# Loading x one row later and moving three weight splits, in a fused attention and mixture-of-experts kernel

**Profile.** One profiled execution on the slowest core, in us unless ns is written; L12 is line 12 of the kernel. 1 busy time (PEld: TensorE's weight loads), 2 busy tenths in 40 slices (PEclk: granted clock), 3 DMA queues, 4 the chain that ended last, 5 costly groups with the idle time before them and its releaser, 6 DMA issues. The chain is left out here.

```text
span 1223.6 us, 21467 instructions
## 1 busy us (share of the span) xinstructions
PE 1151.3 (94%) x5638; PEld 708.2 (58%) x5639; DVE 760.6 (62%) x1255; ACT 509.8 (42%) x936; POOL 787.7 (64%) x523
## 2 busy tenths in 40 slices
PE   6999999999999999999999998959999999999994
PEld 2445545555545555555458987836666666666662
DVE  5677776776767767767765835645545555555553
ACT  2456666666666666656652323421111111111110
POOL 1597887977878878778880177545555555555553
PEclk8899999999999999999989999979999999999998
DMA  6667677677686686775534688634455556667771
GB/s 177 183 164 211 189 183 208 183 197 202 183 205 184 178 218 188 195 195 157 162 126 165 229 300 285 221 114 138 154 161 165 168 188 184 211 204 218 216 235 61
DMA packets 116301, 229.49 MB, mean 188 GB/s; under 512 B 19038, under 2 KB 21854, under 8 KB 116256
## 3 DMA queue, kind: packets, MB, share of 16 engines
q1 hardware_dynamic: 84496, 159.30, 44.7%
q0 software_dynamic: 23632, 54.19, 15.0%
q10 hardware_dynamic: 8128, 15.47, 4.2%
HBM read 149.35 MB, written 97.86 MB: 202 GB/s over the span
## 5 line engine op out<-in xcount | busy, mean ns | idle before, releaser
L1277 DVE TENSOR_REDUCE row_max<-bank 128x1 f32<-128x512 f32 x512 | 342.0, 685 | 153.9 <-PE bank L894 151.4
L1130 ACT ACTIVATE probsT<-bank 128x512 f32<-128x512 f32 x512 | 299.7, 596 | 201.8 <-PE bank L906 198.8
L688 POOL TENSOR_TENSOR key_sum<-key_sum,probsT 128x1024 f32<-128x1024 f32 x128 | 302.9, 2396 | 0.0
L894 PE MATMUL bank<-k_stack,q_stack 96*128 96x512 f32 x512 | 278.3, 547 | 8.4 <-DVE row_max L1277 2.9
L684 POOL TENSOR_TENSOR key_sum<-probsT 128x1024 f32<-128x1024 f32 x64 | 152.1, 2388 | 112.2 <-ACT probsT L1130 112.2
L906 PE MATMUL bank<-q_stack,k_stack 99*128 99x512 f32 x512 | 207.6, 406 | 3.5 <-ACT probsT L1130 3.4
L894 PEld LDWEIGHTS bank<-k_stack,q_stack 96*128 96x128 f32 x512 | 98.2, 192 | 168.7 <-DVE row_max L1277 129.6
L1256 ACT ACTIVATE gated<-bank,slot_info 128x256 f32<-128x256 f32 x71 | 33.6, 473 | 319.8 <-PE bank L1045 319.8
L1064 PE MATMUL bank<-down_sb,act_hT 128*128 x284 | 140.2, 616 | 8.1 <-issue 5.3
L753 POOL DMA_INDIRECT out<-partner_rows,slot_info x71 | 73.0, 1028 | 113.0 <-DVE partner_rows L1590 106.6
L1038 PE MATMUL bank<-gate_up_hi,rows_hi 128*128 x284 | 137.9, 486 | 1.6 <-ACT rows_hi L1248 1.6
(11 more groups left out here) (146 smaller groups left out, 1724.0 us busy)
## 6 DMA issues: line engine op xcount, KB each, us to landing
expert_rows_dram<-zero_rows SPq DMA_DIRECT2D x16, 1152.0 KB, 7.2
expert_rows_dram<-rows_out SPq DMA_DIRECT2D x71, 256.0 KB, 3.1
k_stack<-hi_dram SPq DMA_DIRECT2D x60, 256.0 KB, 6.5
q_stack<-hi_dram SPq DMA_DIRECT2D x60, 256.0 KB, 7.1
x_row<-in_x SPq DMA_DIRECT2D x16, 512.0 KB, 3.9
rows_ext_dram<-hid SPq DMA_DIRECT2D x16, 512.0 KB, 5.8
hidT_dram<-hidT SPq DMA_DIRECT2D x16, 512.0 KB, 3.0
tok<-hidT_dram SPq DMA_DIRECT2D x16, 512.0 KB, 4.7
```

The costliest lines, as they stand in the source:

```text
L688: nc.gpsimd.tensor_tensor(total, total, probs(k), ALU.add).then_inc(added, 1)
L894: nc.tensor.matmul(logit_bank[i % 2][:, :], q_stack[par][g][0:K_LOGIT, h, q * P:(q + 1) * P], k_stack[par][g][0:K_LOGIT, h, :], start=True ...
L1130: nc.scalar.activation(probsT[:, j, :], key_bank[j % 2][:, :], ACT.Exp, scale=SCALE).then_inc(probs_ready, 1)
L1277: nc.vector.tensor_reduce(row_max[g][:, i:i + 1], logit_bank[i % 2][:, :], AX.X, ALU.max)\
```

**Old kernel.**

| | before |
|---|---|
| time, median of 3 runs | 1227.21 us (1226.97 to 1231.52) |
| profiled execution: its time / its span | 1225.32 us / 1223.6 us |
| busy over the span: TensorE, VectorE, GpSimd, ScalarE | 94%, 62%, 64%, 42% |
| busy TensorE in 650 to 800 us | 136.3 of 150 us |
| DMA load of tok, issue to landing, min / median / max | 4.3 / 4.7 / 9.6 us |
| store of x plus shared output, median; the last one | 7.0 us; 2.8 us |
| one piece subtracted on VectorE, median; longest | 1.215 us; 3.356 us |
| TensorE idle between the second and the third stage | 12.3 us |

**Reference program.**

```python
def _L0_cond_ref(x, mask, Wq, Wo):              # x: (16, 256, 512)
    q = jnp.transpose(x, (0, 2, 1)) @ Wq.T      # 8 heads; q is also k and v
    scores = scale * jnp.einsum('bhqd,bhkd->bhqk', qh, qh)
    logits = (scores * cmask + (1.0 - cmask) * NEG) * rmask
    ctx = jnp.einsum('bhqk,bhkd->bhqd', jax.nn.softmax(logits, axis=-1), qh)
    return jnp.transpose(ctx @ Wo.T, (0, 2, 1))

def _L0_ffn_ref(hidden_states, router_w, gate_up_w, down_w, shared_gate_w, shared_up_w, shared_down_w):
    x = hidden_states.reshape(-1, Dd)           # 4096 tokens of 512
    shared = jax.nn.silu(x @ shared_gate_w) * (x @ shared_up_w) @ shared_down_w
    top_val, top_idx = jax.lax.top_k(x @ router_w, K)        # E = 8, K = 2
    xin = probs.T[:, :, None] * x[None]         # probs = sigmoid of the chosen
    gate, up = jnp.split(jnp.einsum('etd,edf->etf', xin, gate_up_w), 2, axis=-1)
    expert_out = jnp.einsum('eti,eid->etd', jax.nn.silu(gate) * up, down_w)
    return (shared + expert_out.sum(axis=0)).reshape(Bb, Ss, Dd)

x = x + _L0_ffn_ref(_L0_cond_ref(x, cond_2048, Wq, Wo), ...)
```

**Modification.** SyncE issues each load of x one row later, between the token load and the store of the preceding row; put as one sequence, the token load now stands ahead of the load of x that waits for a store. GpSimd subtracts no pieces any more. In row 13 one piece more (3) is split, in row 14 two (4, 5). Of the four pieces left for the end, VectorE subtracts two ahead of the last `add_x` (before: three) and two behind it (before: two there and two on GpSimd).

```diff
-        EARLY = [c for c in reversed(range(CHUNKS)) if c >= 7]
-        LATE = [c for c in reversed(range(CHUNKS)) if c < 7]
-        BY_POOL = LATE[-2:]
-
-        def early_in(b):
-
-            return EARLY[2 * (b - 9):2 * (b - 8)] if b >= 9 else []
+        SPLIT_IN = {9: (15, 14), 10: (13, 12), 11: (11, 10), 12: (9, 8), 13: (7, 3), 14: (4, 5)}
+        LATE = (6, 2, 1, 0)
+        ORDER = [c for b in SPLIT_IN for c in SPLIT_IN[b]] + list(LATE)
...
             load_x_in(0)
-            load_x_in(1)
             store_hidden(B - 1, [(name, tail(name)) for name in ("tail_hid0", "tail_hid1")])
             load(4)
+            load_x_in(1)
             store(0)
-            load_x_in(2)
...
             for b in range(2, B):
                 if b + 3 < B:
                     load(b + 3)
+                load_x_in(b)
                 store(b - 1)
-                if b + 1 < B:
-                    load_x_in(b + 1)
...
-            for c in BY_POOL:
-                pool.wait_ge(weights_hi_ready, CHUNKS - c)
-                nc.gpsimd.tensor_tensor(weight_chunk(gate_up_lo, c), weight_chunk(gate_up_raw, c),
-                                        weight_chunk(gate_up_hi, c).bitcast(F32), ALU.subtract).then_inc(weights_lo_ready, 1)
             pool.wait_ge(info_loaded, 16)
...
-                for c in early_in(b):
+                for c in SPLIT_IN.get(b, ()):
                     upper_weights(c)
...
-                dve.wait_ge(weights_hi_ready, CHUNKS - c)
+                dve.wait_ge(weights_hi_ready, ORDER.index(c) + 1)
...
-                for c in early_in(b):
+                for c in SPLIT_IN.get(b, ()):
                     lower_expert(c)
-            for c in LATE[:3]:
+            for c in LATE[:2]:
                 lower_expert(c)
             add_x(B - 1)
-            for c in LATE[3:]:
-                if c not in BY_POOL:
-                    lower_expert(c)
+            for c in LATE[2:]:
+                lower_expert(c)
```

More of the change, by code:

```diff
@@ L397, in tiles_in @@
             return (NT + of - 1 - i) // of
-        EARLY = [c for c in reversed(range(CHUNKS)) if c >= 7]
-        LATE = [c for c in reversed(range(CHUNKS)) if c < 7]
-        BY_POOL = LATE[-2:]
-        def early_in(b):
-            return EARLY[2 * (b - 9):2 * (b - 8)] if b >= 9 else []
+        SPLIT_IN = {9: (15, 14), 10: (13, 12), 11: (11, 10), 12: (9, 8), 13: (7, 3), 14: (4, 5)}
+        LATE = (6, 2, 1, 0)
+        ORDER = [c for b in SPLIT_IN for c in SPLIT_IN[b]] + list(LATE)
+        assert sorted(ORDER) == list(range(CHUNKS))
         block = attention.enter_context(nc.Block())
```

**Outcome.** The kernel now needs 1.2% less time.

| | before | after |
|---|---|---|
| time, median (lowest to highest) | 1227.09 us (1226.37 to 1231.52) | 1213.38 us (1211.47 to 1214.83) |
| ratio to before, 95% interval | | 0.9877 [0.9856, 0.9898] |
| profiled execution: its time / its span | 1225.32 / 1223.6 us | 1214.83 / 1213.1 us |
| TensorE idle between the second and the third stage | 12.3 us | 10.6 us |

What follows compares the result with a forecast made beforehand. TensorE was taken to bound the second stage, with waits for the addition of x, and nearly full DMA engines to limit the gain: 1227.2 - 6 (rows) - 3.1 (step) = 1218 us, 8 in 10 between 1213 and 1223 us.

Steps and rivals of the forecast that it cites:

- mechanism: Second stage, 640 to 809 us: the token load leaves SyncE's wait for a store to land and goes out once its buffer is free.
- the cap on the gain of the row loop: 710 to 770 us, weights coming in: with DMA engines 87 to 91% busy, only about 7 us can be saved before they are full.
- 6 us for the row loop: Second stage: gain taken from TensorE's 9.5 us of waits for the addition of x and some clock, held down by the DMA engines.
- Sharing with x: Second stage: the token load no longer shares the DMA engines with a load of x issued just ahead; no size of its own.
- the forecast's 3.1 us: Step to the third stage: 1.1 us from VectorE and 2.0 us from GpSimd, all on the path as TensorE stands idle.
- 1.1 us for the piece less ahead of the last addition of x: Step to the third stage: VectorE subtracts two pieces instead of three first, so the last addition of x starts about 1.1 us earlier.
- 2.0 us for the free GpSimd: Step to the third stage: without GpSimd's subtractions the first gather starts 2.0 us earlier, the last store landing 2.8 us after issue.
- The other side: Second stage: x comes behind tokens on full DMA engines, ten rows lose 1 us more each, some 1234 us; slower by over 0.5%: 0.03.

**Why the kernel got faster by more than forecast.**

The forecast was 9.2 us faster, 1218 us, between 1213 and 1223 us; measured were 13.7 us faster, 1213.4 us against 1227.1 us (ratio 0.9877, with an interval of 0.9856 to 0.9898, which makes 15.1 us). The direction and the mechanism were right. The step that failed is the cap on the gain of the row loop, read from the busy share of the DMA engines: 6 us, where 13.05 us came.

**The main cause.** The kernel works row by row there; "rows 3 to 15" is the time from the silu of row 3 to that of row 15 on ScalarE, and "the step" that from the silu of row 15 to the first tile of the third stage. Before, SyncE issued the token load behind a load of x that waited for a store to land. ScalarE waited 28.0 us for tokens, VectorE's addition of x stood behind them, and TensorE waited 9.5 us for it; its granted clock was 0.66 behind some of the waits (720 to 725 and 740 to 745 us). With the token load ahead of that wait, ScalarE waits 2.3 us and TensorE 0.8 us, and the rows 3 to 15 take 102.9 us instead of 115.9 us. Of this 8.7 us are idle time of TensorE and 4.3 us its busy time, with the mean granted clock at 1.00 instead of 0.97. SyncE's order alone, with the weights untouched, made the kernel 9.3 us faster and shortened those rows by the same 13.05 us.

**The term that was too small: 6 us for the row loop.** The forecast read the busy share of the DMA engines, 0.87 to 0.91, as nearly full, and concluded that of the 60 us from 710 to 770 us only about 7 us could be saved; it took 6 us, though TensorE's waits of 9.5 us and its lowered clock would have allowed more. The engines were not the limit: SyncE's new order alone moved the same bytes, and its rows 3 to 15 took 13.05 us less. In that stretch of the kernel before they worked at about 400 GB/s and fell to 26 to 142 GB/s once a row, a mean of 305 GB/s; after the change they held about 390 GB/s up to 760 us, with TensorE busy throughout, and the share then read 1.06. By rates, the 18.31 MB moved in those 60 us take some 47 us at 390 GB/s (an estimate), so that the cap was about 13 us in that stretch, not 7 us. The five rows from silu(7) to silu(12), which lie in it for the most part, took 54.1 us before and 42.5 us after, 11.6 us less. The Trainium skill warns of just this: "Perfetto Trace Analysis", section "Identifying the Most-Contended Engine", wants DMA judged by the HBM bandwidth that it uses and not by occupancy. The trace agrees: a share of 0.87 went with 315 GB/s and one of 1.06 with 395 GB/s. A copy of 512 KB more in each of eight rows, which no computation used, does not settle it: it lengthened rows 3 to 15 of the kernel before by 11.8 us, as full engines would have it, though they still had their holes (311 GB/s), and those of the changed kernel by 4.8 us only. So the holes were not free room for more traffic: with the copies beside them the loads and stores of the chain landed in 10.1 to 10.7 us instead of 7.1 to 9.7 us.

**Sharing with x: half right.** The forecast also said that the token load would no longer share the engines with a load of x issued just ahead. With the wait kept and only the two loads swapped, tokens landed in 6.3 us instead of 8.8 us and the rows 3 to 15 were 5.5 us shorter, so that sharing did cost time. But in the changed kernel the token load is still issued some 2 us behind a load of x, and lands in 8.1 us. What it gains is lead: it goes out as soon as its buffer is free, 10.4 us before its use, where before it went out 10.2 us after that moment (the tokens of row 12).

**What was not foreseen: a loss of 2.6 to 4.6 us in row 3.** Moving every load of x one row later put that of row 1 half a microsecond behind the token load of row 4. TensorE then waited 2.5 us instead of 0.9 us for the hidden rows and ran for 5 us at a granted clock of 0.50 (1.2 of 2.4 GHz). In six traces with that load late the row took 21.1 to 23.1 us, in three with it early 18.4 to 19.9 us, against 18.5 us before. The place of the load accounts for 1.1 to 1.6 us of waiting; what the lowered clock adds came in all six, but in two of the three others too. With it early the kernel took 1211.4 us beside 1213.2 us of the changed kernel, with intervals that overlap, and showed no gain the first time (1211.8 us, ratio 0.9888 against 0.9877 and 0.9878).

**The step to the third stage: 3.3 us came by itself, and 1.7 us in company.** With the weights moved alone the step was 3.3 us shorter (16.64 instead of 19.93 us) and the kernel 3.0 us faster; that this meets the forecast's 3.1 us is in part luck. Its 1.1 us for the piece less ahead of the last addition of x were there (the last store goes out 7.4 us behind the silu of row 15 instead of 8.5 us). Its 2.0 us for the free GpSimd were 1.3 us, as the gather starts 3.7 us behind the issue of the store and not 2.8 us. The other 0.8 us, which the sum did not have, came from the first gathers: the first took 0.98 us instead of 1.79 us where VectorE was through with its subtractions. With the faster row loop the 64 scatters on GpSimd, which run at their own pace, end last. The load of the slot table waits for them and the last store stands behind it, 1.3 us late. In the three traces of the changed kernel the first tile follows the end of the scatters by 11.0 to 11.2 us, whether the row loop ends early or late: when it ended 2.1 us earlier, the step was 20.37 us, and nothing was won. With half the scatters left out, and with them the second experts of the output, the 1.5 us came back in the trace (16.73 us), but the median did not show it; the store put ahead of the table gave nothing, since the gathers need the table too.

**The other side.** The forecast named a slower outcome in which additions of x wait for x. VectorE does wait for x, 7.7 us in six places, but it has room, and TensorE loses 0.8 us.

**The sum.** By the traces, 13.05 us of the row loop and 1.7 us of the step less 4.6 us of row 3 make 10.1 us, against the 9.1 us of the forecast: the loss in row 3, which the sum lacked, and the smaller gain of the step hide in the total how far the 6 us were off. By the medians, the order alone 9.3 us and the weights alone 3.0 us make 12.3 us; the whole change made 13.7 us, a difference within the intervals. The medians (13.3 to 13.9 us in three comparisons) show more than the traces do (9.8 to 12.1 us up to the first tile, against the one trace of the kernel before); where the rest lies is open. The third stage alone took 410.3 to 413.4 us in the traces of all kernels. Open, too, is what decides whether the clock falls in row 3: it read 1.00 and 0.66 in the same window of two executions of one kernel with the same wait of 0.9 us.

**What to carry to other kernels.**

A queue that issues in program order passes every wait on to what stands behind it: put the load that the critical engine's chain needs ahead of a load that waits for a store to land. Judge whether the DMA engines are full by their rate slice by slice, against the best rate the same traffic reaches, and not by a busy share: here holes that came back once per row were waits of a chain, and went with the new order; but traffic put into them was paid in full. When a loop gets faster, look for side work with a pace of its own, as the scatters here, that had been hidden by the slower loop, and for what a shifted load now lands beside.

**What the runs showed of the hardware.**

- The DMA engines held 382 to 402 GB/s over windows of 20 us, with loads and stores of 512 KB and 1 MB on two queues (402 GB/s with the extra copy from DRAM to DRAM), while their busy share read 1.05 to 1.06; a share above 0.85 was no sign of a limit (315 GB/s at 0.87).
- A VectorE subtraction of two SBUF tensors of 128x1024 took 1.16 us each in a run of four, and 3.0 us each (6.03 us for two) while GpSimd subtracted two like it in 5.62 us. The Trainium skill, "GPSIMD Engine Reference", section "1. Specifications", has the two engines share SBUF interfaces in such a case; the numbers agree.
- The first gather that GpSimd issues took 1.70 to 1.80 us in the five traces in which VectorE was subtracting weights beside it, and 0.98 us in the nine in which it was not.
- The second stage began between 642.4 and 646.9 us in the traces, though all kernels are the same up to there. The intervals of the ratios are some 4 to 6 us wide, while the rows 3 to 15 took 102.87 us in seven of eight traces of the new order without extra traffic; a term of 1 or 2 us was to be read from the stretch and not from the median.
